# Two reorderings on TensorE in the last cross attention: projection of v before the last values, output product before the second scores

**Trace summary.** How to read it: one execution, slowest core, us unless ns; L and a number is a source line. 1 busy time by engine, 2 the same in 40 slices (tenths; PEclk the granted TensorE clock), 3 DMA queues, 4 the chain that set the end, 5 groups by cost and what they waited for, 6 DMA issues and landing times. The chain is left out here.

```text
span 3379.9 us, 60387 instructions
## 1 busy us (share of the span) xinstructions
PE 2786.5 (82%) x21176; PEld 1994.9 (59%) x21176; DVE 1816.4 (54%) x5841; ACT 1327.1 (39%) x3034; POOL 300.0 (9%) x328
## 2 busy tenths in 40 slices
PE   7998898697689998994787878982899879789875
PEld 5776565596567775652555655652677656555532
DVE  3556455302245565557886774555222356577864
ACT  5776443121256664541113434541222123344433
POOL 0000210000000002000001002113010020011010
PEclk9999999555799999996888989995899989899975
DMA  2000200122200000001001000001010000000000
GB/s 98 1 0 1 71 19 0 75 100 100 89 20 1 0 0 28 1 0 39 0 0 43 1 6 4 0 0 34 6 49 27 1 14 0 7 10 7 7 1 25
DMA packets 26108, 75.00 MB, mean 22 GB/s; under 512 B 11083, under 2 KB 12371, under 8 KB 21207
## 3 DMA queue, kind: packets, MB, share of 16 engines
q1 hardware_dynamic: 25942, 72.89, 6.0%
HBM read 70.78 MB, written 2.10 MB: 22 GB/s over the span
## 5 line engine op out<-in xcount | busy, mean ns | idle before, releaser
L2555 DVE SCALAR_TENSOR_TENSOR x_res<-l2f_ps_y,l2f_by_e,x_res 128x256 f32<-128x256 f32 x128 | 55.9, 478 | 235.5 <-PE l2f_ps_y L2411 235.5
L1298 DVE CUSTOM_DVE_ANT_0 l1a_s_sb<-l1a_ps_s,causal 128x128 f32<-128x128 f32 (+1 forms) x256 | 76.0, 353 | 106.5 <-PE l1a_ps_s L1150 106.4
L820 DVE CUSTOM_DVE_ANT_0 l0x_masked<-l0x_pair,l0x_table 128x256 f32<-128x256 f32 x256 | 90.8, 420 | 63.5 <-PE l0x_pair L540 62.9
L820 DVE CUSTOM_DVE_ANT_0 l1x_masked<-l1x_pair,l1x_table 128x256 f32<-128x256 f32 x256 | 90.7, 420 | 59.2 <-PE l1x_pair L540 58.8
L1288 DVE TENSOR_TENSOR l0a_s_sb<-l0a_s_sb,causal 128x512 f32<-128x512 f32 x64 | 44.7, 699 | 127.9 <-ACT l0a_s_sb L1229 127.9
L1243 ACT ACTIVATE l1a_p_sb<-l1a_s_sb,l1a_row_min 128x128 f32<-128x128 f32 (+1 forms) x256 | 112.5, 444 | 0.2
L2925 ACT ACTIVATE l3x_e<-l3x_pair 128x1024 f32<-128x1024 f32 x64 | 62.3, 1022 | 113.6 <-PE l3x_pair L2826 113.6
L2411 PE MATMUL l2f_ps_y<-l2f_out_part,l2f_put 128*128 128x256 bf16 x768 | 90.0, 280 | 7.4 <-POOLq L2337 4.9
L824 DVE TENSOR_REDUCE l2x_peak<-l2x_pair 128x4 f32<-128x1024 f32 x64 | 75.4, 1220 | 37.5 <-PE l2x_pair L540 36.1
L2376 PE MATMUL l2f_ps_x<-l2f_pick,l2f_x_part 128*128 128x256 bf16 x768 | 87.4, 277 | 8.0 <-DVEq L2548 8.0
L2796 PE MATMUL l3x_pair<-l3x_qz,l3x_kz 32*128 32x256 f32 x1024 | 77.8, 412 | 16.3 <-DVE arena L2963 7.5
(11 more groups left out here) (746 smaller groups left out, 7046.2 us busy)
## 6 DMA issues: line engine op xcount, KB each, us to landing
l0f_w<-in_l0f_w_first SPq DMA_DIRECT2D x16, 1024.0 KB, 6.7
l0f_w<-in_l0f_w_second SPq DMA_DIRECT2D x8, 1024.0 KB, 5.8
l2f_wd<-in_l2f_wd SPq DMA_DIRECT2D x8, 768.0 KB
arena<-in_l0f_w_slot SPq DMA_DIRECT2D x2, 2048.0 KB, 8.0
arena<-in_l2f_wu SPq DMA_DIRECT2D x4, 682.0 KB
arena<-in_l2a_rpb SPq DMA_DIRECT2D x1, 2144.0 KB
l2a_rpb_t<-in_l2a_rpb_t SPq DMA_DIRECT2D x1, 2144.0 KB, 9.0
ctx_t<-in_ctx_t SPq DMA_DIRECT2D x1, 2048.0 KB, 16.9
```

The costliest lines, as they stand in the source:

```text
L820: last = dve.tensor_tensor_reduce(masked[:, 2 * half + j, cols], src[:, j, cols], tab, 1.0, -3e38, ALU.add, ALU.max, peak[t % 2][:, i, at: ...
L1298: last = dve.tensor_tensor_reduce(s_sb[t % 2][:, j, cols], ps_s[j][:, cols], core.causal[:, i, 0:KEYS[i]], 1.0, 3e38, ALU.add, ALU.min, ro ...
```

**Timings so far.**

| what | value |
|---|---|
| median of 3 runs | 3369.58 us (3362.53 to 3375.19) |
| the profiled execution's own time | 3381.59 us |
| its span | 3379.9 us |
| PE busy | 2786.5 us (82%) |
| PEld busy | 1994.9 us (59%) |
| DVE busy | 1816.4 us (54%) |
| ACT busy | 1327.1 us (39%) |
| mean granted TensorE clock | 0.882 |

**Reference program.**

```python
Q = split_heads(query @ Wq + bq); K = split_heads(key @ Wk + bk); V = split_heads(value @ Wv + bv)
energy = einsum('bhqd,bhkd->bhqk', Q, K) / sqrt(16)
energy = where(mask == 0, -1e10, energy)
attention = softmax(energy, axis=1)            # over the heads
x = einsum('bhqk,bhkd->bhqd', attention, V)    # (B, S, 256) after a transpose
return x @ Wo + bo
```

**Change tried.** Two calls in TensorE's program of a turn change places. The output product of batch m-3 stands ahead of the second scores of quarter 1 instead of behind them, and the projection of v for batch m-1 stands ahead of the values product of quarter 0 instead of behind it. The programs of the other engines, the tables and the semaphores are the same.

```diff
             def turn(m, par):
                 for t in range(GROUPS):
+                    if t == 1 and of_batch(m, 3):
+                        output(m)
                     less_top(m, par, t)
                     if t == 0 and of_batch(m, -1):
                         ring_free(m, "xt")
                         pe.wait_ge(x_brought, m + 1)
                         turn_x(xb)
-                    if t == 1 and of_batch(m, 3):
-                        output(m)
                     if t >= 2 and of_batch(m, -1):
                         project(m, t - 2)
                     if t < 3 and of_batch(m, 0):
                         scores(m, par, t + 1)
                     if t == 3 and of_batch(m, -1):
                         scores(m + 1, 1 - par, 0)
-                    values(m, par, t)
                     if t == 0 and of_batch(m, 1):
                         project_v(m)
+                    values(m, par, t)
```

**Estimate beforehand.** The chain between TensorE and VectorE was taken to set a turn's length in the last cross attention. Minus 2.1, plus 1.7, plus 0.4 us a turn gave about 0 us over six turns: 3369 us, range 3360 to 3379.

**Outcome.** Change in run time: +0.70%.

| | before | after |
|---|---|---|
| median, 5 runs each | 3371.98 us | 3396.22 us |
| lowest to highest | 3362.53 to 3380.62 us | 3383.40 to 3400.91 us |
| the profiled execution's own time | 3381.59 us | 3396.61 us |
| its span | 3379.9 us | 3394.9 us |
| PE busy | 2786.5 us | 2800.8 us |

The ratio of after to before is 1.0070, with a 95% interval of 1.0048 to 1.0091. The instructions are the same 60387; TensorE was busy for 14.3 us more on the same work. In the two profiled executions the stage took 311.1 us before (from VectorE's first L2996, at 2966.41 us, to its last addition L3021, at 3277.55 us) and 328.3 us after (2964.06 to 3292.39 us), so the loss lies in this stage.

What follows compares the result with a forecast made beforehand.

Steps and rivals of the forecast that it cites:

- the projection of v fills TensorE's wait for the scaled probabilities: Last cross attention, ahead of the older batch's last values: the projection, about 3.3 us, wholly fills a 2.10 us wait.
- the saving of about 2.1 us a turn: TensorE's gain per full turn from running the projection of v during the wait for scaled probabilities.
- the turn that the forecast was read from: The one turn shown in the timeline before, where TensorE's wait for scaled probabilities was read as 2.10 us.
- the earlier output product must then wait about 1.7 us for ScalarE's copies: Ahead of the moved output product, TensorE stands idle about 1.7 us until ScalarE has copied the values and v.
- The wait of the third quarter's scores for an exponential: Behind the second scores, the third quarter's scores wait for a bank that an exponential frees: estimated 0.4 us.
- The sum of the two, about zero a turn: Per full turn of the last cross attention: minus 2.1, plus 1.7, plus 0.4 us, about zero.
- 1 us of error in each: Allowance for error per turn over the six turns that have both moves, making 6 us.
- The strongest way to the other side: Waits near 4.6 us hide the whole projection: about 3 us a turn, 3352 us; faster by over 0.5% had chance 0.09.

**Why the prediction was wrong.**

The forecast was no change, 3369 us in a range of 3360 to 3379; the kernel took 3396.22 us, 0.7% more than before.

- That the projection of v fills TensorE's wait for the scaled probabilities was right; the saving of about 2.1 us a turn was right in size for some turns only. With this move alone the turns at full clock shrank from 37.06 to 34.96 us, but from 36.44 to 34.96 in the turn that the forecast was read from: its 2.10 us are the wait of the weight load, and the matmuls stood idle there for 1.70. The kernel took 3357.49 us, ratio 0.9942 (0.9921 to 0.9963).
- That the earlier output product must then wait about 1.7 us for ScalarE's copies was right: it was 1.57 to 2.48 us in the six turns. The wait of the third quarter's scores for an exponential, estimated at 0.4 us, was 0.25 us.
- The sum of the two, about zero a turn, is near for the two turns that were at full clock in both kernels: 37.32 us before and 37.18 after, and 36.44 before and 36.97 after.
- The step that failed is to take one turn at full clock for all six and to allow only 1 us of error in each. The sum priced the new idle by its length, with rows at full clock only, and did not ask what TensorE's clock does behind it. In four of the six turns the granted clock fell from 1.00 to 0.50 in this idle or within 0.3 us of its end, and the output product and part of the second scores behind it ran at half rate: 1.91 to 2.08 us for its first two products, which take 1.12 us at full clock. Three of these turns took 40.67 to 41.63 us, against 36.97 us at full clock. Before, one of the six turns had a long fall, of 14 us, behind a wait of 2.39 us for probabilities.
- The strongest way to the other side was given as a faster one, 3352 us, by waits for the probabilities near 4.6 us in most turns. TensorE's idle at the place that the projection now fills was at most 2.39 us in the trace before. The slower one, a fall of the clock behind the new idle, was not weighed, although the trace before had a turn with 14 us at half clock.

The main cause of the loss is the idle of TensorE ahead of the output product, behind which its clock is halved for 10 us or more in four of six turns. It is shown by the run that put six idle-filling products in its place: the output product then started later still, the turns were 37.84 us, but all six output products ran at full rate (1.03 us for the first two products), and the kernel took 3372.42 us instead of 3396.22 us. That the move of the output product is what brings the idle is shown by that move alone: TensorE waited 1.24 to 2.28 us ahead of the output product, and the kernel took 3411.36 us, ratio 1.0107 (1.0077 to 1.0137).

The price of a fall differs with the order behind the idle. With the projection moved and only the same wait put ahead of the second scores, while the output product stayed behind them, the kernel took 3377.95 us: the clock fell in three of six turns, but was back after about 3.4 us, and a fall cost 1.4 to 1.7 us instead of 3.7 to 4.7 us. Why the clock came back sooner there is not shown.

The page "TensorE: Matmul & The Clock Gate" of the Trainium skill, in its section "HAM oscillation — how this bites in real kernels", describes a kernel whose products wait for data ahead of each block, so that the array drops to half rate and block after block starts slowly. This trace agrees in kind, with a wait for another engine's copies instead of for transfers: in four of six turns the first pieces of the output product took 1.91 to 2.08 us instead of 1.12. The waits that this section of the Trainium skill shows are about 3 to 5 us long; here the clock fell at waits of 1.57 to 2.48 us.

Two things stay open: why the clock fell at an idle of 1.66 us ahead of the output product at 3074.53 us and not at one of 1.66 us ahead of 3157.64 us in the same run, and what sets how long it stays down.

**What to carry to other kernels.**

When a reordering moves an idle of TensorE, look at what the granted clock does behind the new place; a sum from full-clock rows alone can come out at zero and the kernel still be slower, as here by 0.7%. Of two moves that are made together, time each by itself: here the projection alone was worth 0.6%, and the other alone lost 1.1%. Ahead of a product that needs another engine's copy, leave independent products that cover the copy; here the second scores, 2.8 us long, covered copies of 1.4 us.

**What the runs showed of the hardware that was not expected.**

- The length of one idle does not decide by itself: after the change, idles of 1.57, 1.65 and 1.66 us ahead of the output product were each followed by half rate, and idles of 1.65 and 1.66 us at the same place in two other turns were not. Before it, an idle of 2.39 us ahead of the values was followed by half rate, and one of 2.38 us was not.
- Work that adds nothing can pay. Six products into a bank that is overwritten took 2.7 us a turn, against an idle of 1.66 us, and the kernel was 24 us faster with them.
- The clock was at 0.50 for 10 to 14 us where the float32 output products stood first behind the idle, and for about 3.4 us where the second scores, with their bf16 products, did. The number format is not the whole of it: with the output product alone moved, a fall behind a wait of 2.40 us for probabilities was over after about 3.4 us too, and only float32 products had run in it.
